# A folded one-batch layout for a perceiver layer, with gate and up weights that are not transposed

## Chip, cores and metric

The kernel runs on the 8 cores of one Trainium2 chip. The cores exchange nothing; each reads its own inputs from HBM and writes its own part of the output. The metric is the device time in microseconds of the slowest core.

## What is computed

The input `x` has 8 batches of 64 tokens of 512 numbers, in float32. Of the context only the first 64 tokens count. The layer has three parts, each added to `x` behind a layer norm:

```
x = x + xattn(layernorm(x), ctx)      # autocorrelation attention
x = x + attn(layernorm(x))            # k, v summed over tokens
x = x + ffn(layernorm(x))             # quantised feed-forward

xattn: Q, K, V = projections; corr = irfft(rfft(Q) * conj(rfft(K))).mean(-1)
       w, idx = top_k(corr, 4); w = softmax(w)
       out = sum over k of w_k * roll(V, idx_k);  out @ Wo + bo
attn:  q, k = q/|q|, k/|k|;  out = q * sum_t(k * v);  out @ W_out + b_out
ffn:   h = silu(xq @ gate_q.T) * (xq @ up_q.T);  out = quant(h) @ down_q.T
```

`fp4_quant_dequant` works on blocks of 16 inputs: the scale is the block's largest magnitude over 6, each value is divided by it, rounded to the grid 0, 0.5, 1, 1.5, 2, 3, 4, 6, and multiplied back. It is applied to the tokens, to `h` and to all three weight matrices (gate and up 1408x512, down 512x1408), at run time.

## The kernel before

Two cores share two batches. Both hold the 128 tokens of the pair as 128 partitions of 512 numbers and compute everything up to `h` twice; in the last product each makes its own half (`OUT_D` = 256) of the output columns.

Nothing is scheduled automatically. Each engine has a hand-written program, a string of stage names that it works off strictly in order: `LOADS` for the DMA queue, `PE_ORDER`, `ACT_ORDER`, `DVE_ORDER`, `POOL_ORDER`. Semaphores connect them.

Weights of the feed-forward come in pieces into a ring of `NRAW` = 8 buffers `raw`: pieces 0 to 10 are 128 rows of gate beside the same rows of up (128x1024), pieces 11 to 14 are parts of down (768 or 640 columns). A piece `i` goes through these stages:

- `R` (VectorE, L567) largest magnitude of each block, `C` (L570) the scale, `V` (L607) its reciprocal, `Z` (L611) the reciprocal's sign and rounding.
- `N` (GpSimd, L400) multiplies the piece by the reciprocals.
- `A` (ScalarE, L518 or L507) a square that bends the numbers so that one addition of a large constant rounds them to the grid.
- `S` and `T`, add and subtract the constant: on VectorE (L578, L581) or, for the pieces in `POOL_ROUND`, on GpSimd (L404, L408) with an extra `B` on ScalarE (L512).
- `W` (GpSimd, L416) multiplies by the scales.
- `t`, two for each piece: TensorE transposes the 128x128 squares (L821) into PSUM and ScalarE copies them to `wgu` or `wd` (L422), since a product contracts over partitions and the inputs of a row lie along it.

The tokens and `h` go through lower-case stages of the same kind, `r c v n a s d m`. Their small arrays `amx_x`, `scl_x`, `rcp_x` lie in SBUF. Gate and up are multiplied in four chunks of columns (`g0 u0` to `g3 u3`, L967), `h` is quantised and transposed by chunk (`hT`), and the last product `dn` (L986) follows by chunk.

Ahead of that stands the attention: a Fourier transform of the normed tokens (`xdft`), `k`, `q`, `v`, the swapped copy `ks`, products and their sums by head (`prod`, `spec`), correlation (`corr`), the four largest lags and their softmax (`topk`, `topi`, `topw`), the gains (`ab`), the inverse transform (`ot`), the projection `y`; then norm b (`lnb`), `kk`, `vv`, `qT`, `kvT`, norms (`kn`, `qn`), `z`, norm c (`lnc`). The three norms call one helper `rsqrt` (L554 to L560). `wkk`, `wvv`, `wqq` are loaded into the buffers of `wk`, `wv`, `wq` once these have been used. A `fill` stage (L876) multiplies zeros into a bank that nobody reads.

The helper that adds a product's passes:

```
for k in range(KT):
    if ready(k):
        pe.wait_ge(*ready(k))
    ins = pe.matmul(dst, a[:, k, :], w_sb[w][:, k, cols], start=not biased and k == 0,
                    stop=k == KT - 1)
```

A float32 matmul of the program is two matmul records in the trace (each with its weight load), a transpose is one. "Bank" is a PSUM bank; `last_bank` is one of them.

## Time and profile before

| | us |
|---|---|
| median of 3 runs (133.63 to 134.59) | 134.34 |
| span of the profiled execution, slowest core | 132.7 |
| what lies around the span (134.34 - 132.7) | 1.6 |
| spans of the 8 cores | 129.4 to 132.7 |
| TensorE busy | 115.1 |
| VectorE busy | 108.7 |
| GpSimd busy | 77.6 |
| ScalarE busy | 54.6 |

The profiled execution has no time of its own beside its span: the 1.6 us are worked out against the median of the runs. All times in the trace count from the span's start. A busy share is an average; TensorE's includes idle matmuls and matmuls that wait in the array at half the clock.

### The profile page before, as it was taken

To read this page: it belongs to the slowest core of one execution; us is meant where nothing else is said; L and a number is where in the kernel's file an instruction comes from. 1 tells how busy PE (TensorE), PEld (TensorE's weight loads), DVE (VectorE), ACT (ScalarE), POOL (GpSimd) and SP (SyncE) were. 2 spreads that over 40 slices of the span, in tenths; PEclk is the share of its full clock that TensorE was granted. 3 is DMA by queue.
4 is the path that set the end of the run, shared out by engine and by line. 5 is a ranking of instruction groups with operands and counts; after the bars stand their busy time and mean duration, and the time that the engine had idled before them with its cause. 6 is when DMAs were issued, how large, how long until landed. Compare 5 with 4: busy or idle time off the path is not lost.

```text
span 132.7 us, 1572 instructions; the slowest of 8 cores (129.4 to 132.7 us)
## 1 busy us (share of the span) xinstructions
PE 115.1 (87%) x506; PEld 82.6 (62%) x506; DVE 108.7 (82%) x180; ACT 54.6 (41%) x98; POOL 77.6 (58%) x46
## 2 busy tenths in 40 slices
PE   6669999969599971999999999529999997998991
PEld 7655647823588841344798899425435446887991
DVE  0521796799996599997999999999998999999931
ACT  4001307801554632246632091647615454373530
POOL 1005145698452999199749956195999199580300
PEclk9999999999977997569888888875888888888888
DMA  4899999899999993000040048200000000000001
GB/s 157 189 325 290 304 336 343 96 326 347 348 338 314 342 373 138 0 0 0 15 151 0 0 127 223 84 0 5 0 0 2 0 0 0 0 0 0 5 0 40
DMA packets 4331, 17.31 MB, mean 130 GB/s; under 512 B 610, under 2 KB 867, under 8 KB 3299
## 3 DMA queue, kind: packets, MB, share of 16 engines
q1 hardware_dynamic: 4324, 17.22, 41.4%
q8 instruction: 4, 0.07, 0.2%
q14 instruction: 3, 0.02, 0.1%
HBM read 17.09 MB, written 0.13 MB: 130 GB/s over the span
## 4 chain that ended last, share of the span: by engine, by line
PE 54%; DVE 29%; issue 10%; DMA 4%; SPq 1%; ACT 0%; DVEq 0%
PE bank L815 18%; PE bank L967 7%; PE bank L821 5%; PE bank L849 5%; PE last_bank L986 5%; DMA ctx_sb<-in_ctx 4%; PE bank L933 3%; PE bank L909 3%; PE bank L839 2%; DVE xn L675 2%; DVE h_sb L581 2%; DVE xn L650 2%; DVE h_sb L574 2%; DVE scl L570 2%; DVE h_sb L578 2%
## 5 line engine op out<-in xcount | busy, mean ns | idle before, releaser
L400 POOL TENSOR_TENSOR raw<-raw,rcp 128x1024 f32<-128x1024 f32 (+2 forms) x15 | 27.2, 1814 | 33.1 <-DVE rcp L611 33.0
L416 POOL TENSOR_TENSOR raw<-raw,scl 128x1024 f32<-128x1024 f32 (+2 forms) x15 | 28.1, 1878 | 8.2 <-DVE raw L581 7.9
L967 PE MATMUL bank<-wgu,xqT 128*128 128x512 f32 (+2 forms) x64 | 24.8, 549 | 0.0
L567 DVE TENSOR_REDUCE amx<-raw 128x64 f32<-128x1024 f32 (+2 forms) x15 | 16.6, 1107 | 7.0 <-DMA raw<-in_w_gate_up 7.0
L967 PEld LDWEIGHTS bank<-wgu,xqT 128*128 128x128 f32 x64 | 13.0, 230 | 9.4 <-issue 8.9
L821 PE MATMUL bank<-early_sb,raw 128*128 128x128 f32 x110 | 17.4, 305 | 0.0
L821 PEld LDWEIGHTS bank<-early_sb,raw 128*128 128x128 f32 x110 | 14.8, 156 | 2.7 <-issue 2.0
L422 ACT ACTIVATE wgu<-bank 128x512 f32<-128x512 f32 x22 | 12.4, 592 | 5.2 <-PE bank L821 5.1
L404 POOL TENSOR_TENSOR raw<-raw,vb 128x1024 f32<-128x1024 f32 (+1 forms) x5 | 10.9, 2185 | 4.4 <-ACT vb L512 4.4
L518 ACT ACTIVATE va<-raw 128x1024 f32<-128x1024 f32 (+2 forms) x10 | 9.5, 946 | 6.8 <-POOL raw L400 3.5
L581 DVE SCALAR_TENSOR_TENSOR raw<-va,raw 128x1024 f32<-128x1024 f32 (+2 forms) x10 | 11.2, 1119 | 0.1
L578 DVE SCALAR_TENSOR_TENSOR raw<-va,raw 128x1024 f32<-128x1024 f32 (+2 forms) x10 | 11.1, 1114 | 0.0
L408 POOL TENSOR_TENSOR raw<-vb,raw 128x1024 f32<-128x1024 bf16 (+1 forms) x5 | 10.3, 2062 | 0.2
L849 PE MATMUL bank<-bias_sb,pick_sb 1*128 1x256 f32 (+1 forms) x16 | 9.5, 708 | 0.0
L821 PE MATMUL bank<-early_sb,xn 128*128 128x128 f32 x8 | 1.9, 382 | 7.4 <-DVE xn L650 4.0
L876 PE MATMUL bank<-idle 128*128 128x128 f32 x30 | 6.9, 412 | 1.0 <-POOL idle L390 1.0
L607 DVE RECIPROCAL rcp<-scl 128x64 f32<-128x64 f32 (+2 forms) x15 | 7.6, 506 | 0.1
L876 PEld LDWEIGHTS bank<-idle 128*128 128x128 f32 x30 | 6.3, 311 | 2.1 <-issue 1.1
L611 DVE TENSOR_SCALAR rcp<-rcp 128x64 f32<-128x64 f32 (+2 forms) x15 | 6.8, 452 | 0.1
L876 PE MATMUL last_bank<-idle 128*128 128x128 f32 x44 | 6.8, 307 | 0.0
L986 PE MATMUL last_bank<-wd,hT 128*128 128x128 f32 x44 | 6.8, 310 | 0.0
L876 PEld LDWEIGHTS last_bank<-idle 128*128 128x128 f32 x44 | 6.3, 221 | 0.8 <-issue 0.8
(120 smaller groups left out, 195.7 us busy)
## 6 DMA issues: line engine op xcount, KB each, us to landing
raw<-in_w_gate_up SPq DMA_DIRECT2D x11, 512.0 KB, 13.9
wk<-in_Wk SPq DMA_DIRECT2D x1, 1024.0 KB, 9.5
wq<-in_Wq SPq DMA_DIRECT2D x1, 1024.0 KB, 13.4
wv<-in_Wv SPq DMA_DIRECT2D x1, 1024.0 KB, 15.9
wo<-in_Wo SPq DMA_DIRECT2D x1, 1024.0 KB, 23.9
wk<-in_Wkk SPq DMA_DIRECT2D x1, 1024.0 KB, 17.5
wv<-in_Wvv SPq DMA_DIRECT2D x1, 1024.0 KB, 10.9
wq<-in_Wqq SPq DMA_DIRECT2D x1, 1024.0 KB, 14.4
```

The source lines that it names most:

```text
L400: pool.tensor_tensor(blocks(piece(i)), blocks(piece(i)), per_block(rcp[:, i % NI, :], i), ALU.mult).then_inc(s["pool_norm"], 1)
L416: pool.tensor_tensor(blocks(piece(i)), blocks(piece(i)), per_block(scl[:, i % NS, :], i), ALU.mult).then_inc(s["pool_w"], 1)
L422: return act.activation(dst, src, ACT.Copy)
L567: return mark(dve.tensor_reduce(dst, blocks(data), AX_X, ALU.max, apply_absolute_value=True))
L578: return mark(dve.scalar_tensor_tensor(data, bend, GRID, data, ALU.add, ALU.add))
L581: return dve.scalar_tensor_tensor(data, bend, GRID, data, ALU.add, ALU.subtract)
L815: ins = pe.matmul(dst, a[:, k, :], w_sb[w][:, k, cols], start=not biased and k == 0, stop=k == KT - 1)
L821: ins = pe.transpose(dst[:, j * P:(j + 1) * P], src, ident)
L849: pe.matmul(dst[:, 0:cols.stop - cols.start], pick_sb[0:1, picked, :], bias_sb[0:1, row, cols], start=True, stop=False)
L876: pe.matmul(dst[:, 0:P], idle[:, :], idle[:, :], start=True, stop=True)
L967: ins = pe.matmul(dst[:, 0:w], xqT[:, k, :], wgu[:, "gu".index(st), k, a:a + w], start=k == 0, stop=k == KT - 1)
L986: ins = pe.matmul(dn[:, r * P:(r + 1) * P], hT[:, j, :], wd[:, j, r * P:(r + 1) * P], start=(st, i) == dns[0] and j == a // P, stop=(st, i ...
```

## The change

Each core now has one batch, 64 tokens, and no work is done twice but the quantising of the weights: every core quantises all of gate, up and down. The 64x512 tokens are folded into 128 partitions of 256 numbers: partition 64*h + t holds half h of token t. Sums over a whole token therefore need the partner partition, which a matmul with the matrix `pair` adds (`pair0` to `pair2`, and `norm`).

- Products write the two halves of their columns to partitions 0 to 63 and 64 to 127 (`product`): 8 matmuls of 256 columns each, with 64 columns of weights, whose results stand below one another.
- Gate and up are laid out by the host so that partition 32*g + b holds input block b (of 32) of the g-th quarter of a half's rows. A quantisation block is 16 neighbouring numbers of a partition as before, and `W` writes it into `wgu[p, e, column]`, e the place in the block: a strided write. There is no `t` stage for the 11 gate and up pieces. A product of one e contracts over the 32 blocks only, so `gu` is 16 e x 2 halves x 4 groups = 128 matmuls of 32 rows, 64 weight columns and 352 columns, each group into its own bank. They are one stage behind `W10`, not four chunks.
- The tokens' transposes for it, `xq0` and `xq1`, are 64 matmuls of 64 columns with 32 weight columns each.
- Down has 5.5 pieces of 1024 columns instead of 2.75: 16.5 in all instead of 13.75. `t` has 11 stages instead of 30, `NRAW` is 11, and a `raw` buffer comes free with `W` instead of `t`. `dn` is 6 stages, 22 matmuls of 256 columns.
- `Z` is gone. `amx`, `amx_x`, `scl_x`, `rcp_x` and the steps of the norms lie in PSUM (`small`). `topi` and `topw` are replaced by `match_replace` (L658) and one masked product (L662).
- `bqc` and the broadcast load `bout_bc` are gone (the biases come as rows and through matmuls of 2 partitions), `wkk`, `wqq` and `wvv` have buffers of their own.
- 13 `fill` stages with 55 matmuls; before 8 stages with 37. The number behind @ in `PE_ORDER` is the bank.

```diff
-NB = P // SEQ
-SHARE = CORES * NB // BATCH
-OUT_D = D // SHARE
+NH = 2
+HALF = D // NH
...
-NRAW = 8
+NRAW = 11
...
-POOL_ROUND = (1, 3, 6, 9, 12)
+POOL_ROUND = (2, 5, 8, 12)
...
-    piece0 rows early ctx piece1 wk x late bqc wq piece2 wv piece3 bout piece4 wo piece5 wkk piece6 piece7 wvv
+    piece0 x early ctx rows piece1 wk late wq piece2 piece3 wv piece4 wo piece5 piece6 wkk piece7 wqq piece8 wvv
...
+        small = stack.enter_context(nc.psum_tensor("small", [P, 512], F32))
+        amx = [small[:, i * PCOLS:(i + 1) * PCOLS] for i in range(2)]
...
-                    sp.wait_ge(s["pe_wt"], 2 * (u - NRAW) + 2)
+                        sp.wait_ge(s["pool_w"], i - NRAW + 1)
...
-                    pool.tensor_tensor(blocks(piece(i)), blocks(piece(i)), per_block(scl[:, i % NS, :], i),
+                    dst = blocks(piece(i))
+                    if i < NGU:
+                        dst = wgu[:, :, i * PCOLS:(i + 1) * PCOLS].rearrange("p e c -> p c e")
+                    pool.tensor_tensor(dst, blocks(piece(i)), per_block(scl[:, i % NS, :], i),
...
+            def product(dst, aT, w, biased=True):
+
+                for k in range(KT):
+                    h, j = divmod(k, PER)
+                    for c in range(NH):
+                        ins = pe.matmul(dst[c * 64:c * 64 + 64, 0:HALF], aT[:, j * P + h * 64:j * P + h * 64 + 64],
+                                        w_sb[w][:, k, c * HALF:(c + 1) * HALF],
+                                        start=k == 0 and not biased, stop=k == KT - 1)
...
+                    for e in range(8):
+                        for g in range(G):
+                            ins = pe.matmul(dst[32 * g:32 * g + 32, e * 64:(e + 1) * 64], blocks(xq[:, :])[:, :, 8 * i + e],
+                                            ident[0:64, 0:64], start=True, stop=True)
...
-                elif st in ("g", "u"):
+                elif st == "gu":
...
+                    for e in range(EL):
+                        if e % 8 == 0:
+                            pe.wait_ge(s["act_xq"], e // 8 + 1)
+                        if e == 0:
+                            pe.wait_ge(s["pool_w"], NGU)
+                        for c in range(NH):
+                            for g in range(G):
+                                part = slice(32 * g, 32 * g + 32)
+                                ins = pe.matmul(bank("gu", g)[64 * c:64 * c + 64, 0:2 * GW], xqT[part, e, :],
+                                                wgu[part, e, c * 2 * GW:(c + 1) * 2 * GW], start=e == 0, stop=e == EL - 1)
```

What this makes of the engines' programs is shown at three places. First TensorE, from the turned tokens (`xn` or `xq`) to the first transposes behind the first gate product. Before:

```order
L821 MATMUL bank<-early_sb,xn 128x128 x4
L821 MATMUL bank<-early_sb,raw 128x128 x4
L876 MATMUL last_bank<-idle 128x128
L967 MATMUL bank<-wgu,xqT 128x512 x8
L821 MATMUL bank<-early_sb,raw 128x128 x8
```

Now (`pool` is the five banks):

```order
L781 MATMUL pool<-idle 128x128 x10
L878 MATMUL pool<-early_sb,xq 32x64 x64
L894 MATMUL pool<-wgu,xqT 64x352 x128
L917 MATMUL pool<-early_sb,raw 128x128 x4
L781 MATMUL pool<-idle 128x128
```

Four transposes and a first chunk of 8 matmuls have become 64 small matmuls and one stage of 128.

Then VectorE from the first stage `u` (gate times up) on. Before, where the work on pieces stands between the steps of `h`:

```order
L781 TENSOR_TENSOR h_sb<-bank,silu 128x512
L567 TENSOR_REDUCE amx_x<-h_sb 128x32
L570 TENSOR_SCALAR scl_x<-amx_x 128x32
L570 TENSOR_SCALAR scl<-amx 128x48
L638 RECIPROCAL rcp_x<-scl_x 128x32
L567 TENSOR_REDUCE amx<-raw 128x40
L574 SCALAR_TENSOR_TENSOR h_sb<-h_sb,rcp_x 128x512
L607 RECIPROCAL rcp<-scl 128x48
L578 SCALAR_TENSOR_TENSOR raw<-va,raw 128x768
```

Now, from the last step `m` of the large part of `h` to the last `m` of the small part, behind which only `out` stands:

```order
L581 TENSOR_TENSOR h_sb<-h_sb,small 128x528
L506 TENSOR_SCALAR scl<-small 128x32
L535 RECIPROCAL rcp<-scl 128x32
L509 SCALAR_TENSOR_TENSOR raw<-va,raw 128x1024
L513 SCALAR_TENSOR_TENSOR raw<-va,raw 128x1024
L509 SCALAR_TENSOR_TENSOR raw<-va,raw 128x1024
L513 SCALAR_TENSOR_TENSOR raw<-va,raw 128x1024
L509 SCALAR_TENSOR_TENSOR raw<-va,raw 128x512
L513 SCALAR_TENSOR_TENSOR raw<-va,raw 128x512
L509 SCALAR_TENSOR_TENSOR h_sb<-va,h_sb 128x176
L513 SCALAR_TENSOR_TENSOR h_sb<-va,h_sb 128x176
L581 TENSOR_TENSOR h_sb<-h_sb,small 128x176
```

The rounding of the last three pieces (14, 15, 16) now stands behind the large part of `h` and ahead of the small one's.

Last GpSimd, from the last four `W` of gate and up to the first of down (`wgu` as output is the strided write; in the program before all outputs are `raw`):

```order
L372 TENSOR_TENSOR raw<-vb,raw 128x1024
L364 TENSOR_TENSOR raw<-raw,rcp 128x1024
L382 TENSOR_TENSOR wgu<-raw,scl 128x64x16 x3
L364 TENSOR_TENSOR raw<-raw,rcp 128x1024 x3
L382 TENSOR_TENSOR raw<-raw,scl 128x1024
```

`gu` waits for the last of the three `wgu` rows, which 22 operations `N` and `W` and three pairs `S`, `T` lead up to.

## Rows read from the trace of the kernel before

**Rows 1.** The page: busy time of the engines, and DMA rate in 40 slices.

```profile
PE 115.1 (87%) x506; PEld 82.6 (62%) x506; DVE 108.7 (82%) x180; ACT 54.6 (41%) x98; POOL 77.6 (58%) x46
GB/s 157 189 325 290 304 336 343 96 326 347 348 338 314 342 373 138 0 0 0 15 151 0 0 127 223 84 0 5 0 0 2 0 0 0 0 0 0 5 0 40
```

**Rows 2.** The chain that ended last, in time: start us, us, what.

```profile
30.81 2.12 DVE hits L715
...
34.14 0.25 DVE wsh L734
...
42.80 3.47 PE bank L815 x16
...
55.60 8.96 PE bank L815 x16
...
86.23 2.31 DVE xn L650
...
90.75 9.16 PE bank L967 x16
...
99.94 0.70 DVE h_sb L781
...
130.10 0.42 DVE out_sb L785
```

**Rows 3.** Groups by line: busy us, mean ns of one, idle time before.

```profile
L821 PE MATMUL bank<-early_sb,raw 128*128 128x128 f32 x110 | 17.4, 305 | 0.0
L422 ACT ACTIVATE wgu<-bank 128x512 f32<-128x512 f32 x22 | 12.4, 592 | 5.2 <-PE bank L821 5.1
```

**Rows 4.** VectorE in time: start us, us, operation.

```profile
38.39 1.21 DVE L567 TENSOR_REDUCE amx<-raw 128x64 f32<-128x1024 f32 x1
39.52 1.21 DVE L578 SCALAR_TENSOR_TENSOR raw<-va,raw 128x1024 f32<-128x1024 f32 x1
...
47.59 1.84 DVE L557 SCALAR_TENSOR_TENSOR tmp<-mv,inv_root 128x1 f32<-128x1 f32 x1
...
51.47 1.00 DVE L675 TENSOR_SCALAR xn<-bank,mv,inv_root 128x256 f32<-128x256 f32 x2
...
77.58 0.16 DVE L557 SCALAR_TENSOR_TENSOR tmp<-mv,inv_root 128x1 f32<-128x1 f32 x1
...
79.91 2.12 DVE L675 TENSOR_SCALAR xn<-x_sb,mv,inv_root 128x512 f32<-128x512 f32 x1
```

**Rows 5.** DMA: an issue with KB and us to landing, and one stretch of a us.

```profile
bout_bc<-in_b_out SPq DMA_DIRECT2D x1, 256.0 KB, 20.0
24.00:25.00 1.00, 1.00 (x6) 0.90 (x5) 1.00 (x4) 0.98 (x2) 0.62 (x1) 1.00 0.87 76
```

**Rows 6.** GpSimd in time.

```profile
47.27 2.15 POOL L408 TENSOR_TENSOR raw<-vb,raw 128x1024 f32<-128x1024 bf16 x1
49.49 1.93 POOL L416 TENSOR_TENSOR raw<-raw,scl 128x1024 f32<-128x1024 f32 x1
```

**Rows 7.** TensorE in time: start us, us, weights' rows*columns, columns.

```profile
9.92 3.78 PE L849 MATMUL bank<-bias_sb,pick_sb 1*128 1x256 f32 x6
...
28.98 0.41 PE L886 MATMUL last_bank<-late_sb,pbd 128*32 128x64 f32 x4 [1.30 <-DVE pbd L694]
29.32 3.70 PE L815 MATMUL bank<-wv,ch 128*128 128x512 f32 x8
...
67.06 1.11 PE L942 MATMUL last_bank<-rkind,kf 128*128 128x2 f32 x8
...
75.55 3.32 PE L821 MATMUL bank<-early_sb,raw 128*128 128x128 f32 x24
...
100.78 8.58 PE L967 MATMUL bank<-wgu,xqT 128*128 128x512 f32 x16
```

**Rows 8.** Stretches: us, PE, PEld, DVE, ACT, POOL busy, granted clock, DMA.

```profile
52.00:56.00 4.00, 3.51 (x7) 1.68 (x8) 4.00 (x6) 1.54 (x4) 1.56 (x1) 0.50 0.00 2
...
100.00:104.00 4.00, 4.00 (x15) 2.18 (x14) 3.93 (x7) 1.50 (x3) 2.65 (x2) 0.81 0.00 0
```

More of the change, by code:

```diff
@@ L16 @@
 BF16 = mybir.dt.bfloat16
-U32 = mybir.dt.uint32
 ALU = mybir.AluOpType
@@ L167 @@
-    prod2 prod3 spec1 Z2 spec2 R3 topk0 topi0 topk1 topi1 topi2 topw0 C3 topw1 topw2 topw3 V3 Z3 R4 o0 C4 o1 V4
-    Z4 R5 S2 C5 T2 statsb0 R6 statsb1 statsb2 V5 lnb0 lnb1 C6 lnb2 lnb3 Z5 lnb4 lnb5 S4 R7 V6 T4 C7 Z6 V7 R8 S5
-    Z7 T5 kn0 kn1 C8 kn2 kv kn3 kn4 V8 R9 Z8 S7 aT0 T7 aT1 R10 qn0 qn1 qn2 C9 qn3 z0 statsc0 z1 statsc1 statsc2
-    V9 lnc0 lnc1 Z9 lnc2 lnc3 lnc4 r0 c0 C10 v0 n0 V10 s0 Z10 d0 m0 S8 R11 C11 T8 V11 R12 Z11 R13 C12 S10 T10
-    V12 Z12 u0 r1 c1 C13 v1 R14 n1 V13 S11 Z13 T11 s1 C14 d1 m1 u1 V14 r2 c2 S13 Z14 v2 n2 T13 s2 d2 S14 m2 u2
@@ L172 @@
-    r3 c3 T14 v3 u3 n3 r4 c4 s3 d3 v4 n4 m3 s4 d4 m4 out
+    R0 statsa0 statsa1 C0 V0 lna0 lna1 lna2 R1 C1 V1 S0 lna3 lna4 lna5 lna6 T0 S1 R2 C2 V2 prod0 prod1 spec0
+    spec1 R3 C3 topk0 topk2 V3 topk1 R4 topk3 C4 V4 topk4 topk5 T1 o0 o1 R5 S3 T3 statsb0 C5 statsb1 V5 lnb0
+    lnb1 lnb2 R6 lnb3 lnb4 lnb5 lnb6 S4 T4 C6 V6 R7 R8 C7 V7 R9 kv S6 norm1 norm0 norm2 norm3 norm4 T6 norm5 C8
+    V8 aT S7 T7 z R10 statsc0 statsc1 C9 V9 lnc0 lnc1 R11 C10 lnc3 V10 R12 lnc2 lnc4 lnc5 lnc6 S9 T9 r0 C11 V11
@@ L173 @@
+    c0 v0 n0 R13 s0 d0 m0 S10 T10 C12 V12 C13 V13 R14 R15 C14 V14 R16 S11 T11 S13 T13 C15 V15 u0 u1 r1 c1 v1 n1
+    r2 c2 v2 n2 s1 d1 m1 C16 V16 S14 T14 S15 T15 S16 T16 s2 d2 m2 out
 """
 POOL_ORDER = """
-    N0 N1 W0 S1 T1 W1 N2 N3 N4 S3 W2 T3 W3 N5 N6 W4 N7 W5 xbout N8 S6 T6 W6 N9 W7 N10 S9 W8 T9 W9 N11 W10 N12
-    N13 W11 S12 T12 N14 W12 W13 W14
+    N0 N1 W0 N2 N3 S2 W1 T2 N4 W2 N5 W3 N6 S5 N7 W4 T5 N8 W5 W6 N9 S8 W7 T8 N10 W8 W9 W10 N11 N12 N13 W11 S12
+    T12 N14 W12 N15 W13 W14 N16 W15 W16
@@ L335, in by_pool @@
             return sum(v in POOL_ROUND for v in range(u + 1))
-        def turned_to(u, part):
-            if u < NPAIR:
-                return wgu[:, part, :, u * P:(u + 1) * P]
-            r, half = divmod(u - NPAIR, 2)
-            first, n = piece_blocks(u)[part]
-            first += DOWN_PARTS[half][0]
-            return wd[:, first:first + n, r * P:(r + 1) * P]
+        bends, before = {}, [0, 0]
+        for st, i in stages(ACT_ORDER):
+            if st == "A" and i not in POOL_ROUND or st == "a":
+                bends[st, i] = tuple(before)
+                before[st == "a"] += 1
         block = stack.enter_context(nc.Block())
@@ L864, in _ @@
+                    turned(dst, src, fwd).then_inc(s[done], 1)
                 elif st == "fill":
                     pe.wait_ge(s["pool_idle"], 1)
[L867 to L876 removed]
+                    b = placed[st, i]
@@ L910, in _ @@
                                         late_sb[:, C_INV + i * P:C_INV + (i + 1) * P],
-                                        start=i == 0 and k == 0, stop=i == 1 and k == KT - 1)
+                                        start=i == 0 and j == 0, stop=i == 1 and j == PER - 1)
                     if i:
```

1022 lines of the change are left out of this document (492 added, 530 removed).

## The prediction

> **What bounds the kernel now.** I read the busy times first, then the chain, then each engine in time. TensorE is busy 87% and VectorE 82% [rows 1], but an average hides the stages. The chain [rows 2], with VectorE in time beside it [rows 4], shows one long dependent path: the softmax weights `wsh` are there at 34.4 us, the tokens of norm b at 52.5, of norm c at 82.0, the quantised tokens at 88.5, the first gate chunk ends at 99.9, and `out` ends at 130.5. So 88.5 us go by before the feed-forward's first product, and 42 from there to the end. Three things stretch the path.
>
> First, VectorE is held up while GpSimd works. A step on one number per partition takes 0.16 us at 77.58 and 1.84 at 47.59, where GpSimd is in an operation from 47.27 to 49.4 [rows 4, 6]. `xn` from SBUF (512 columns) takes 2.12 us, the same operation twice from a bank with 256 columns 1.00 for both. The chain meets six such stalls by my count (`hits`, two small steps near 48 to 51, one near 78, `xn` at 79.91, `xn` at 86.23), some 1.5 us each.
>
> Second, products of 128 tokens. Third, the transposed weights: 110 transposes of raw pieces and 22 copies of 0.59 us [rows 3]; they fill waits before 88 us, but stand between the gate chunks after it.
>
> DMA bounds only the start. From the third slice on it moves about 0.33 MB a us; one dip to 96, with the DMA engines 0.87 busy at 76 GB/s, falls where the broadcast of `b_out` lands (its landing took 20.0 us) [rows 1, 5].
>
> **Part by part.** Prices of one: VectorE on 1024 columns 1.13 us from start to start, on 256 about 0.43 (an estimate between a quarter of that and the 0.50 of `xn`), a step on one number 0.16 to 0.2 [rows 4]; ScalarE 0.4 to copy 256 columns (an estimate from 0.59 for 512 [rows 3]); GpSimd 1.93 for `N` and `W`, 2.15 for `S` and `T` [rows 6]; TensorE at the clock of 0.81, the level of the second half [rows 8], 0.54 us for a record of 512 columns (8.58/16) [rows 7], so 0.36 for 352, and 0.138 for a record of 128 by 128 (3.32/24), of which the load alone sets as much (1.11/8 with 2 moving columns).
>
> *Loads.* By the sizes of the arrays 17.9 MB. By cumulated bytes `wk` lands at 12.8 us, `late` at 13.5, `wq` near 17, piece 4 at 24, `wvv` at 42.4, piece 9 at 44. Separate buffers and no broadcast take about 3 us and one stop away.
>
> *Attention to `wsh`.* `k` starts at 13.4 behind the bias and idle matmuls, at half the clock. A record of 256 columns costs up to 0.47 there (3.78 for the equal of eight [rows 7]), 16 of them 7.5; two column halves at once half of that. As a part should meet the higher clock I take 3.4; in series it would be up to 4 more. `k` ends at 16.8. Four records of `xdft` 0.9, copy of `k`, `ks` and its copy, bias: `q` starts at 20.2 and ends at 22.5 (2.3, between half and full clock). `prod` and `spec` 1.7: 24.2. Correlation and copy 0.7: 24.9, which `R3` (24.2 to 25.4) covers. Then `topk0`, `topk2` 0.5, `V3` 0.5, `topk1` 0.1, `R4` 1.1, mask 0.4, `C4 V4` 0.7, three small steps 0.5 and 0.4 of hand-offs: `wsh` at 29.6. The 2.12 of `hits` goes; the masked product reads two SBUF operands and may still be held up to 1.9.
>
> *To norm b.* Weights turned and copied 0.6, `ab` 0.6, two `o` 0.8, `ot` 0.8 past them, copy 0.4: 32.8. `y` is 16 records of 256 columns, which took 3.47 for two halves of 128 tokens [rows 2]; halves at once 1.8 to 2.1. So 34.7, then `R5 S3 T3`, queued behind the second `o`, end at 35.1; stats 0.6, `C5 V5` 0.6, partner sums and two small steps 0.5, `R6` 1.1, four small steps, 0.5 for `xn`: 39.0 against 52.5.
>
> *To norm c.* `kk`, `qq`, `vv` at 2.1 each with 0.5 of bias: 47.1 (before, 16 records of 512 took 8.96 at half clock [rows 2, 8]). `kv` 0.4, `S6 T6` 2.3, five small steps 1.0, `C8 V8` 0.6, `aT` 0.5: 52.1; `z` 2.1: 54.2. All of them wait for the one ahead in VectorE's order. Between its norm steps VectorE has `S7 T7 R10 V9 R11 V10 R12`, some 8 us: `xn` at 61.8. `S9 T9` 2.3, quantising with `V11 R13` inside: last `m0` at 68.9 against 88.5. This part gives 19.6 us.
>
> *GpSimd.* From 28.3 on it has no gap: 17 `N` and `W` at 1.93 and six `S`, `T` at 2.15 make 45.7, `W10` ends at 74.0 if the strided write costs nothing. Bounds: nothing, or, as no row has such a write, twice the operation, 11 x 1.93 = 21 us more; I take nothing, as the output is one of three streams.
>
> *Turning the tokens.* 64 matmuls, 128 records, 32 weight and 64 moving columns. Four records with such sizes took 0.41 and the next began 0.34 after the first [rows 7]; half of 0.138 is 0.069. 8.8 us, where four transposes and their copy stood before. It ends at 77.7, so `W10` is hidden by 3.7 us; that cover goes first if GpSimd is slower.
>
> *Gate and up.* 128 matmuls, 256 records, each streams 352 columns at 0.36: 92 us one after the other. Fewer rows do not shorten a record: with one row, the 6 bias records (1024 columns in two passes) cost the full 3.78 [rows 7]. No row of before has two matmuls in different parts of the array. From below the weight loads of 64 columns set the pace, 0.069 each: 17.7 us; from above 92. I take the lower end, since the four row blocks share neither rows nor banks, the two column halves write to other partitions, and streaming in eight blocks would need only 11.5. It ends at 95.4. Before, the two gate-up streams of the first halves alone took 9.2 and 8.6.
>
> *Tail.* Silu 0.6, `u` 1.05, quantising 528 columns 3.8 with 176 between (1.2): the large `m` ends 7 us behind. Then `S14 T14` (0.3 of `C16 V16` ahead) to 9.6, `S15 T15` to 13.1 since ScalarE's square has only one `va`, `S16 T16` to 15.0, the small part 16.2; `W15`, `W16` on GpSimd 16.0; last transposes, copies, `dn5` and `out` 19.5, the store 1.9: 21.4 us. Against 99.9 to the end, 30.6, this is 9 us less, as no chunks follow.
>
> The idle matmuls end behind a wait each; 55 x 2 records x 0.138 is 15 us, laid in waits; I charge nothing, and 1 us if one stage is late. What they cost if the wait is gone is their own time, at most 2.8 for the ten ahead of `xq`.
>
> Sum: 68.9 + 8.8 + 17.7 + 21.4 = 116.8 of span, against 132.7. For hand-offs between engines, which my steps round away, 1.6; for what lies around the span 1.6 (134.34 against 132.7). 120.0 us.
>
> The Trainium skill speaks against the largest term. Its page "TensorE: Matmul & The Clock Gate", in "Part 3: Packing small matmuls — row/col tiling", says that matmuls start and end strictly in program order; that is the second rival below. No row here shows it. By the same part's measurement, 3.07 times for four row blocks at 512 columns, the gate product would take an estimated 30 us and the total come to 132.
>
> The Trainium skill, page "SBUF — State Buffer", section "Who interferes with whom", says that a VectorE operation with at most one SBUF input, outside the two-port modes, does not wait for GpSimd. The trace agrees so far: `xn` from a bank 0.50, from SBUF 2.12 [rows 4]. If it did not hold in the new places, some ten stalls of 1.5 would come back, 15 us.
>
> **The rivals.**
>
> 1. *Row blocks in parallel, column halves not*, as both halves read the same 32 partitions. Then 64 records per row block x 0.36 = 23 us; or row blocks only partly overlap, up to 30. For it: a row block has one place to read from. Against it: nothing in these rows. 125 to 132; I write 127.
>
> 2. *Strict order; slower.* Each matmul is two passes on one block. The second must wait for the first, and whatever stands behind it waits too, so only the second pass of one and the first of the next overlap: 128 x 0.36 = 46.2 us, 28.5 more. 148.5 us. VectorE can't use the time, since in its order `S14` to `T16` stand behind `u0`. It decides from 32 us for the product on (17.7 and the 14.3 by which 120.0 lies under 134.3). For it: records of one matmul stand together in the trace; against it: nothing in these rows.
>
> 3. *The strided write doubles `W`.* `W10` at 95.2, 17.5 past the tokens: 137.5 us. It decides where `W` costs more than 1.93 + (3.7 + 14.3)/11 = 3.6 us. Against it: the time of a GpSimd operation here does not follow its kind of operand much (1.93, 2.15).
>
> 4. *Cold clock or stalls.* TensorE now waits more, and the clock stood at 0.50 from 52 to 56, behind its wait for norm b [rows 8]. A product at half clock costs 3.4 instead of 1.8 to 2.1; three of them and the turning of the tokens (8.8, up to 11) make 6 to 8 more. Against it: the idle matmuls stand in these waits. 127 us.
>
> 5. *It does not do what it says*: blocks run one after another. 92.4 - 17.7 and 7 products x 1.8: 207 us.
>
> **How the numbers follow.** Forecast 0.50 (own range 113 to 124), rival 1 0.17, 4 0.12, 2 0.15, 3 0.04, 5 0.02. The range 113 to 132 holds the forecast, 1 and 4, 0.79. Of rival 1 a part ends near 132. A measurement of this kernel tells about 1% from no change. Faster by over 1%: 0.50 + 0.17 + 0.12 = 0.79, less 0.01 for rival 1's end: 0.78; same 0.02 (the ends of rivals 1 and 3); slower 0.20.
>
> **What would show it.** In the profile after: `gu`'s records start 0.07 us apart and the stage takes 16 to 19 us (0.09: rival 1; 0.18: rival 2). `wgu<-raw,scl` on GpSimd 1.9 us. No VectorE operation on one number over 0.3 us. `m0` ends by 67 to 72. Behind `gu` 20 to 23 us to the end. The forecast is wrong if the stage `gu` is over 30 us, or if `W10` ends after the tokens are turned.

## The result, and the profile after

The changed kernel takes **121.67 us** (median of 4 runs, 121.43 to 121.89), the kernel before 133.99 in the same session: ratio 0.909, 95% interval 0.904 to 0.913. The forecast was 120.0 with a range of 113 to 132. The total is near, but the stages are not: three large terms were wrong and cancelled. Some executions are slower, with one half of the cores over 1% longer than the other at a lower clock or the whole over 1.5% above the fastest; ratios leave them out, medians count all.

The page of the changed kernel, to be held against [rows 1]: span, busy times, granted clock and DMA rate in 40 slices.

```profile
span 119.5 us, 2045 instructions; the slowest of 8 cores (113.5 to 119.5 us)
...
PE 87.3 (73%) x784; PEld 58.6 (49%) x784; DVE 82.2 (69%) x152; ACT 44.4 (37%) x73; POOL 80.7 (67%) x48
...
PEclk9999999985955898559968998555589888859999
...
GB/s 125 195 297 301 321 332 351 332 322 347 333 365 317 355 343 328 319 318 144 156 0 9 79 3 0 0 5 0 5 0 5 3 0 0 0 5 0 0 0 44
```

VectorE went from 108.7 us busy to 82.2 and TensorE from 115.1 to 87.3, while GpSimd rose only from 77.6 to 80.7, so the work was not merely moved. The DMA dip of [rows 5] is gone: from the third slice to the eighteenth none is under 297. The cores' spans differ by 6.0 us, where before they differed by 3.3 (129.4 to 132.7); the clock row shows several stretches of half clock. The time is that of the slowest core, here core 1, and everything below is read there unless said otherwise.

What TensorE waited for on core 1: us in total, times, longest.

```profile
PE pool L878 <- DVE xq L576: 9.6, 1, 9.6
...
PE pool L894 <- POOL wgu L382: 1.2, 1, 1.2
```

The first is the wait for the quantised tokens, the second one in which the gate product waits for the last gate-up weights `W10`. The forecast had a cover of 3.7 us there.

TensorE in time on core 1 from the projection `y` to norm c, in the form of [rows 7] and with the stages of [rows 2]:

```profile
36.81 3.44 PE L753 MATMUL pool<-wo,oT 128*64 128x256 f32 x16 [0.56 <-ACT oT L388]
...
41.30 1.36 PE L781 MATMUL pool<-idle 128*128 128x128 f32 x10
44.53 0.41 PE L847 MATMUL pool<-early_sb,xn 128*128 128x128 f32 x2 [1.87 <-DVE xn L626]
...
45.92 2.96 PE L753 MATMUL pool<-wkk,xT 128*64 128x256 f32 x16
...
49.96 3.68 PE L753 MATMUL pool<-wqq,xT 128*64 128x256 f32 x16
...
54.20 1.95 PE L753 MATMUL pool<-wvv,xT 128*64 128x256 f32 x16
```

The three last product rows are equal work. `wvv` takes 1.95 us, `wqq` 3.68: the half clock, 1.2 instead of 2.4 GHz. The records of a product also tell it without the clock column: one lasts 379 ns at the full clock and 634 at half. Core 0, whose span is 6 us shorter, beside core 1 (records: min/median/max ns, first and last start):

```profile
L753 PE MATMUL pool<-wqq,xT x16: 379/379/430, 46.6 to 48.2; 128*64 128x256 f32 x16
```

```profile
L753 PE MATMUL pool<-wqq,xT x16: 634/634/689, 50.0 to 53.0; 128*64 128x256 f32 x16
```

From first to last start a product takes 1.57 us at the full clock and 3.05 at half. In the eight cores `k` met the half clock in five, `qq` in two, and `y`, `kk` and the product with `W_out` met it wholly or in part in all. For `k` this is read from the time of the records. The clock column says 0.50 there on cores 2, 5 and 6; on cores 1 and 4, whose clock entries begin only at 19.4 and 17.2 us, it says 1.00 although the records take as long.

The gate product and the turning of the tokens, on core 1 (records: min/median/max ns, first and last start), and the gate product's weight loads in time:

```profile
L878 PE MATMUL pool<-early_sb,xq x128: 286/311/321, 79.2 to 82.6; 64*32 64x64 f32 x128
```

```profile
L894 PE MATMUL pool<-wgu,xqT x256: 454/530/845, 84.0 to 95.9; 32*64 32x352 f32 x128
L382 POOL TENSOR_TENSOR wgu<-raw,scl x11: 1952/1966/2132, 16.3 to 81.9; 128x1024 f32<-128x1024 f32 x11
```

```profile
84.66 0.30 PEld L894 LDWEIGHTS pool<-wgu,xqT 32*64 32x64 f32 x8 [0.28 <-issue]
85.25 0.30 PEld L894 LDWEIGHTS pool<-wgu,xqT 32*64 32x64 f32 x8 [0.29 <-issue]
```

256 records of 352 columns take 12.34 us (84.05 to 96.39), each lasting some 0.5 us: they run eight at a time. The loads come in bursts of eight, which start 0.587 us apart here at the half clock, take 0.30 us and leave 0.29 in between. The loads therefore do not set the pace, the streaming of eight records does. 32 bursts of 0.587 would be 18.8 us. The stage takes less, since the clock came back:

```profile
core 1: us, PE busy (x) PEld busy (x) DVE busy (x) ACT busy (x) POOL busy (x), PEclk, DMA share, GB/s
84.00:86.00 2.00, 1.95 (x32) 1.13 (x40) 1.90 (x4) 0.23 (x1) 2.00 (x2) 0.50 0.04 8
86.00:88.00 2.00, 2.00 (x48) 1.02 (x40) 2.00 (x3) 1.14 (x2) 2.00 (x2) 0.58 0.00 0
88.00:90.00 2.00, 2.00 (x64) 1.14 (x56) 1.28 (x2) 1.91 (x3) 2.00 (x2) 1.00 0.00 0
```

The count of records in 2 us, 32 at 0.50 and 64 at 1.00, is the clock again. `W` with its strided write takes 1.97 us, against 1.93 for a contiguous one in [rows 6].

### The profile page after: what moved, and what is told of

It is laid out like the page before. It is cut to its first block and busy times, and to the rows that moved or that the text cites. A ratio compares the mean times of both kernels' runs of the same rounds, so it can differ in the third digit from the quotient of the medians.

```text
span 119.5 us, 2045 instructions; the slowest of 8 cores (113.5 to 119.5 us)
## 1 busy us (share of the span) xinstructions
PE 87.3 (73%) x784; PEld 58.6 (49%) x784; DVE 82.2 (69%) x152; ACT 44.4 (37%) x73; POOL 80.7 (67%) x48
## 5 line engine op out<-in xcount | busy, mean ns | idle before, releaser
L364 POOL TENSOR_TENSOR raw<-raw,rcp 128x1024 f32<-128x1024 f32 (+1 forms) x17 | 31.9, 1880 | 22.9 <-DVE rcp L535 22.9
L382 POOL TENSOR_TENSOR wgu<-raw,scl 128x1024 f32<-128x1024 f32 x11 | 21.7, 1987 | 5.1 <-DVE raw L513 5.1
L503 DVE TENSOR_REDUCE small<-raw 128x64 f32<-128x1024 f32 (+1 forms) x17 | 19.7, 1172 | 4.4 <-DMA raw<-in_w_gate_up 4.4
L509 DVE SCALAR_TENSOR_TENSOR raw<-va,raw 128x1024 f32<-128x1024 f32 (+1 forms) x13 | 15.2, 1172 | 7.6 <-ACT va L472 7.6
L781 PE MATMUL pool<-idle 128*128 128x128 f32 x110 | 19.0, 328 | 1.9 <-POOL lags L360 1.0
L781 PEld LDWEIGHTS pool<-idle 128*128 128x128 f32 x110 | 17.0, 234 | 4.5 <-issue 3.2
L472 ACT ACTIVATE va<-raw 128x1024 f32<-128x1024 f32 (+1 forms) x13 | 12.9, 993 | 10.2 <-DVE raw L513 4.4
L513 DVE SCALAR_TENSOR_TENSOR raw<-va,raw 128x1024 f32<-128x1024 f32 (+1 forms) x13 | 15.3, 1180 | 0.3
L382 POOL TENSOR_TENSOR raw<-raw,scl 128x1024 f32<-128x1024 f32 (+1 forms) x6 | 10.7, 1785 | 4.5 <-DVE raw L513 4.5
L894 PE MATMUL pool<-wgu,xqT 32*64 32x352 f32 x256 | 12.3, 549 | 1.2 <-POOL wgu L382 1.2
L535 DVE RECIPROCAL rcp<-scl 128x64 f32<-128x64 f32 (+1 forms) x17 | 9.2, 540 | 1.3
## 6 DMA issues: line engine op xcount, KB each, us to landing
raw<-in_w_gate_up SPq DMA_DIRECT2D x11, 512.0 KB, 21.4
w_first<-in_Wv SPq DMA_DIRECT2D x1, 1024.0 KB, 16.4
```

The source lines that it names most:

```text
L364: pool.tensor_tensor(blocks(piece(i)), blocks(piece(i)), per_block(rcp[:, i % NI, :], i), ALU.mult).then_inc(s["pool_norm"], 1)
L382: pool.tensor_tensor(dst, blocks(piece(i)), per_block(scl[:, i % NS, :], i), ALU.mult).then_inc(s["pool_w"], 1)
L472: act.activation(va[:, 0:data.shape[1]], data, ACT.Square, scale=BEND)\
L503: return mark(dve.tensor_reduce(dst, blocks(data), AX_X, ALU.max, apply_absolute_value=True))
L509: return mark(dve.scalar_tensor_tensor(data, bend, GRID, data, ALU.add, ALU.add))
L513: return dve.scalar_tensor_tensor(data, bend, GRID, data, ALU.add, ALU.subtract)
```

## The experiments

All ratios are to the kernel before, with 95% intervals. Each edit is on the changed kernel unless it says otherwise.

**The order of the gate product, and its halves.** Two kernels ask what made the records run beside one another. In the first, all 16 e of one block of the array stand behind one another:

```diff
-                    for e in range(EL):
...
-                        for c in range(NH):
-                            for g in range(G):
+                    pe.wait_ge(s["act_xq"], 2)
+                    pe.wait_ge(s["pool_w"], NGU)
+                    for c in range(NH):
+                        for g in range(G):
+                            for e in range(EL):
```

> The 128 gate-up matmuls of the kernel after in another order: all 16 matmuls of one 32-row, 64-column block behind one another, then the next block's. The same matmuls, results and waits otherwise (all of xqT is waited for first). Theory A (records overlap only with neighbours that use another block, as the engine starts them in order): the stage streams block by block, 16 x 2 x 0.36 us in each of eight, some 92 us instead of 12.3; total 195 to 205 us. Rival B (the engine looks ahead and starts whatever block is free): the stage stays below 20 us, total 121 to 130 us. Between them, a look-ahead over part of a block's 32 records would give 50 to 80 us for the stage.

Measured: 243.6 us. The gate product alone takes 134.4 us, from 84.7 to 219.2. The loads in time, around the end of the first block, and a stretch:

```profile
100.61 0.23 PEld L892 LDWEIGHTS pool<-wgu,xqT 32*64 32x64 f32 x1 [0.36 <-issue]
101.19 0.28 PEld L892 LDWEIGHTS pool<-wgu,xqT 32*64 32x64 f32 x3 [0.36 <-issue]
101.78 0.28 PEld L892 LDWEIGHTS pool<-wgu,xqT 32*64 32x64 f32 x2 [0.30 <-issue]
```

```profile
140.00:180.00 40.00, 40.00 (x77) 15.66 (x76) 0.00 (x0) 0.00 (x0) 0.00 (x0) 0.50 0.00 0
```

One record now starts where eight started before, 0.587 us apart at the half clock. The same matmuls, on the same data, are 11 times slower by their order alone (the theory's 92 us were for the clock of 0.81). The clock stayed at 0.50 for over 100 us although TensorE's row says busy throughout.

The order is not kept strictly, though. At each of the seven changes of block, four times in a row, two records start within 0.06 us of each other. If nothing but the last record of a block ran beside the first of the next, the stage would take 249 steps of 0.587, 146.2 us; with four such pairs at each change it takes 256 - 28 = 228 steps, 133.8, and 134.4 were measured. So the next block's first records get past up to three that still stand ahead of them, which is far too little to help in this order. That each pair has one record of either block is inferred; the trace does not name the block.

In the second the two column halves of a group stand next to each other (`for g` outside `for c`), so that neighbours share their 32 rows:

> The kernel after with the two column halves of a row group behind one another (for g, for c) instead of all four row groups of one half and then of the other (for c, for g). The eight records of a pass are still in eight blocks. Theory A (all eight blocks stream at once, whatever their order within the eight): the stage takes 12 to 13 us as before, total within 0.5% of the kernel after, 121 to 122.5 us. Rival B (two halves of the same rows share a path and only the order hid it): the stage takes 16 to 25 us, total 126 to 134 us.

Measured: 121.04 us, ratio 0.903 (0.898 to 0.909), the gate product 12.3 us on the slowest core: no difference. The forecast's first rival, that halves share a path, is refuted.

**The small arrays.** Only their place is changed:

```diff
-        small = stack.enter_context(nc.psum_tensor("small", [P, 512], F32))
+        small = sb("small", [P, 424])
```

> The kernel after with the small arrays (block maxima, token scales and reciprocals, the norms' middle steps) in SBUF instead of PSUM; the same operations. Theory A (VectorE's operations with two SBUF inputs or a double-rate SBUF copy wait while GpSimd works): steps on one number and the scales of pieces take 1 to 2 us where GpSimd is busy, VectorE's busy time rises from 82 to 100 us or more, total 8 to 16 us more, 129 to 138 us. Rival B (the stalls of the kernel before came from its own longer operations, not from where the arrays lie): 121 to 123 us.

Measured: 135.44 us, ratio **1.012** (1.007 to 1.017). The whole gain of the change hangs on this line. VectorE's groups in this kernel, and the same in the changed one:

```profile
L506 DVE TENSOR_SCALAR scl<-small 128x64 f32<-128x64 f32 x16 | 10.8, 676 | 0.1
L614 DVE SCALAR_TENSOR_TENSOR rs<-small,rho 128x1 f32<-128x1 f32 x3 | 3.8, 1269 | 0.1
...
L563 DVE TENSOR_TENSOR xn<-xn,small 128x256 f32<-128x256 f32 x1 | 1.8, 1819 | 0.0
```

```profile
L506 DVE TENSOR_SCALAR scl<-small 128x64 f32<-128x64 f32 x16 | 3.4, 211 | 0.1
...
L614 DVE SCALAR_TENSOR_TENSOR rs<-small,rho 128x1 f32<-128x1 f32 x3 | 0.5, 157 | 0.1
...
L563 DVE TENSOR_TENSOR xn<-xn,small 128x256 f32<-128x256 f32 x1 | 0.4, 420 | 0.0
```

The operations on two arrays (`L614`, `L563`) cost 1.1 to 1.4 us more each when both lie in SBUF, and `L506`, which has one input, 0.46 us more on average, 7.4 in sixteen. VectorE is busy 98.6 us instead of 82.2. One step with GpSimd idle, the same one beside GpSimd, in this kernel on core 1:

```profile
15.37 0.16 DVE L614 SCALAR_TENSOR_TENSOR rs<-small,rho 128x1 f32<-128x1 f32 x1
...
42.99 1.94 POOL L382 TENSOR_TENSOR wgu<-raw,scl 128x1024 f32<-128x1024 f32 x1
43.15 1.79 DVE L614 SCALAR_TENSOR_TENSOR rs<-small,rho 128x1 f32<-128x1 f32 x1
```

The step ends with GpSimd's operation (44.94 and 44.93 us). The sixteen `L506` of 64 columns divide the same way: eight take 0.16 to 0.20 us where GpSimd is idle for all or nearly all of the step, eight take 0.61 to 2.11 beside its operations. The average hides this. The page "SBUF — State Buffer" of the Trainium skill, in "Who interferes with whom", names both: two SBUF inputs, and a `tensor_scalar` whose operands let it use both ports. Here the trace agrees.

Does the kernel before gain as much from the same edit? It got its arrays of maxima, scales and temporaries in a PSUM bank and one rotating bank fewer:

```diff
-    BANKS = 5
+    BANKS = 4
...
-        tmp = sb("tmp", [P, 3])
+        tmp = small[:, 256:259]
```

> The kernel before, with its small arrays (maxima, scales, reciprocals of pieces and tokens, temporaries of the routing) in a bank of PSUM and one rotating bank fewer; the batches, the gate-up form, the orders and the reads of the 128x704 arrays are untouched. The first experiment on this showed that the changed kernel without this part loses 13.8 us (121.7 to 135.4). Theory (the two gains are separate: small arrays out of SBUF free the shared port in both kernels alike): VectorE busy falls from 108.7 to 90-96 us, y done at 38 or earlier instead of 42.8, time 122 to 127 us, ratio 0.91 to 0.95. Rival (before has too much other waiting, its vector steps read two arrays of SBUF anyway and its chain hangs on TensorE's turnings and the 17.7 us gate-up stage, so the gain needs the change of form): 129 to 133 us, ratio 0.965 to 0.99.

Measured: 129.74 us, ratio 0.969 (0.961 to 0.977). The rival holds, with one reserve: what the bank fewer costs was not measured. VectorE's busy time falls nearly as far as the theory said, from 108.7 to 96.5 us in this row, but the time by 4.3 us only:

```profile
PE 107.1 (85%) x506; PEld 76.1 (60%) x506; DVE 96.5 (76%) x180; ACT 54.3 (43%) x98; POOL 76.4 (60%) x46
```

So the two parts of the change need each other. Everything but the place costs 1.2% (0.7 to 1.7), the place alone gives 3.1%, together they give 9.1%. A likely reason is that with one batch a core the chain runs through VectorE's small steps at nearly every point, while before TensorE's products and turnings stood beside them; no run shows it. Nor does a run split the rest of the change (one batch a core, the missing transposes, the loads) into its parts.

**The idle matmuls, first all of them.** The changed kernel without its 55:

```diff
-    fill108@0 ctx@0 pair0@1 y0@2 fill204@3 k@3 xdft@4 ks@0 fill302@1 q@1 fill403@3 corr@3 v@0 fill504@4 wT@4
+    ctx@0 pair0@1 y0@2 k@3 xdft@4 ks@0 q@1 corr@3 v@0 wT@4
...
```

> The kernel after without its 55 idle matmuls in 13 stages; nothing else is changed. Theory A (the clock): waits of TensorE ahead of the products then pass in idleness, and products behind them run at a granted clock of 0.50 instead of 0.8 to 1.0. The products y, kk, qq, vv, z take 3.0 to 3.7 us each instead of 2.0 to 3.7, and the gate-up product 14 to 19 us instead of 12.3; total 3 to 8 us more, 125 to 130 us. Rival B (they change nothing, as the products after the long waits are at 0.50 anyway): 121 to 122 us. Rival C (they stand in the way): 119 to 121 us.

Measured: ratio 0.912 (0.907 to 0.917) against 0.909 (0.904 to 0.913), no difference that these runs can tell. The ratio is of three executions, 122.05 to 122.52 us. Three others took 125.9 to 126.4, and whether the idle matmuls keep such executions away is not shown. In the three, as they were placed, the 55 bought next to nothing.

**ScalarE's order.** In the changed kernel the softmax's `exp` stands behind the copy of `v` and starts at 29.45, though its input is ready at 27.03; here the two change places.

```diff
-    ... A2 B2 v exp warmsqrt wT ...
+    ... A2 B2 exp v warmsqrt wT ...
```

> ScalarE's order alone: the softmax's exp stands ahead of the copy of v. In the changed kernel exp waited till 29.45 for v's copy although negm was ready at 27.03 and B2 had ended at about 27.7. Theory (that order costs the attention part 1.5 us, since wsh, y and all behind it follow): exp at about 27.8, wsh done 30.6 to 31 instead of 32.3, y end 38.5 instead of 40.2, time 119.8 to 120.6 us, ratio 0.893 to 0.899. Rival (v's copy or the weights' order is late next: ot needs v's product too, and pieces' work on VectorE fills the gap): within 0.4 us of the changed kernel, 121.2 to 122.0.

As a base beside it the unchanged kernel ran again:

> The changed kernel unchanged, as a base for the small differences of this call: 121.2 to 122.0 us, ratio 0.904 to 0.913.

Measured: 120.70 us, ratio 0.893 (0.884 to 0.903) from three executions; the base 121.35 us, 0.913 (0.907 to 0.918) from five. `exp` starts as soon as ScalarE is free:

```profile
25.79 1.15 ACT L462 ACTIVATE vb<-vb,late_sb 128x1024 bf16<-128x1024 bf16 x1
26.85 0.33 ACT L428 ACTIVATE ex<-lags,negm 16x64 f32<-16x64 f32 x1
28.69 0.38 ACT L388 ACTIVATE vf<-pool 128x256 f32<-128x256 f32 x1 [1.51 <-PE pool L753]
```

The last record of `y` starts at 38.5 at the latest among the cores, in the base at 40.1; the latest `m0` is 77.7 instead of 78.1. Between `y` and `m0` 1.1 of the 1.6 us were lost again in this trace; on its two slowest cores `kk` or `qq` stood at half clock (3.05 us from first to last start). Up to `y` the mechanism is as the theory said. That the edit helps is shown, its worth is not settled: 2.6 us by the two ratios and 0.65 by the two medians, with the theory's 1.1 to 1.9 between them.

**The clock ahead of the gate product.** TensorE waits 9.6 us for the tokens. With 50 instead of 10 idle matmuls there:

```diff
-    z@3 fill1004@0 pair2@0 fill1110@4 xq0@4 xq1@2 gu0@0
+    z@3 fill1004@0 pair2@0 fill1150@4 xq0@4 xq1@2 gu0@0
```

> 40 more idle matmuls ahead of the turning of the tokens (50 instead of 10, 0.223 us each at full clock, 11.2 us in all), so that TensorE is busy from 67.1 to about 78.3 where it sat idle for 9.7 us and its clock fell to 0.50 until 88 us. Theory (the half clock that the idle stretch leaves is paid in the turning and the first third of the gate-up stage): turning 3.65 us to 2 us, granted clock at 80 to 88 us 0.8 or more instead of 0.50, gate-up stage 12.34 us to 9.5-11 us, time 118.8 to 120.5 us, ratio 0.885 to 0.899. Rival (the clock is granted for so much work in all, so that what is held here is taken back in the gate-up stage or the down part, or the gate-up stage waits for W10 anyway): 121.0 to 122.5 us, with the granted clock down to 0.5 to 0.8 later in the stage.

Measured: 121.37 us, ratio 0.906 (0.900 to 0.913), not to be told from the base: the rival. TensorE in time and two stretches, slowest core:

```profile
67.52 11.41 PE L781 MATMUL pool<-idle 128*128 128x128 f32 x100
79.63 2.34 PE L878 MATMUL pool<-early_sb,xq 64*32 64x64 f32 x128 [0.70 <-DVE xq L576]
84.41 0.79 PE L894 MATMUL pool<-wgu,xqT 32*64 32x352 f32 x8 [2.44 <-POOL wgu L382]
```

```profile
82.00:84.00 2.00, 0.00 (x0) 0.00 (x0) 1.79 (x6) 0.60 (x1) 1.72 (x2) 1.00 0.00 0
84.00:88.00 4.00, 3.59 (x56) 2.40 (x64) 3.90 (x6) 1.03 (x1) 4.00 (x4) 0.57 0.00 0
```

The turning did fall from 3.65 to 2.34 us, and what it gave became a longer wait for `W10`, 2.44 us instead of 1.2. In that wait TensorE did nothing, and the gate product met the half clock as before.

**`W10` and the tokens both early.** VectorE's order is changed: `C9 V9` ahead of norm c's statistics, `C11 V11 R13` behind `m0 S10 T10`, with 44 idle matmuls ahead of the turning.

```diff
-    V8 aT S7 T7 z R10 statsc0 statsc1 C9 V9 lnc0 ... S9 T9 r0 C11 V11 c0 v0 n0 R13 s0 d0 m0 S10 T10 C12
+    V8 aT S7 T7 z C9 V9 R10 statsc0 statsc1 lnc0 ... S9 T9 r0 c0 v0 n0 s0 d0 m0 S10 T10 C11 V11 C12
```

> VectorE's order so that W10 and the tokens are both early: C9 V9 ahead of norm c's statistics (GpSimd waited 1.24 us for them at 67.6), C11 V11 R13 behind the last m0 and S10 T10, and 44 idle matmuls instead of 10 ahead of the turning. Theory (holding the clock bought nothing in the run with 50 idle matmuls because the gate product then waited for W10, and the clock fell in that wait): m0 at 77.9 instead of 79.1, W10 end at 82.6 instead of 83.9 in the slowest core, gate product from 82.7 and at 10 to 11.5 us, time 118.3 to 120.2 us, ratio 0.883 to 0.897. Rival (the gate-up stage takes 12 us at any clock that it is granted, since the clock falls at its start whatever was ahead): the start 1.3 us earlier is all, 120.0 to 120.7 us.

Measured: 119.50 us, ratio 0.895 (0.891 to 0.900), inside what the theory said, but not for its reason: `W10` ended at 83.0 on the slowest core, where the base has 83.0 as well and the theory 82.6; there TensorE still waited 2.4 us and the product took 11.9 us. On two cores it took 9.73, which no core had shown before. Core 0, one of these two, and core 2, the slowest:

```profile
80.01 9.73 PE L894 MATMUL pool<-wgu,xqT 32*64 32x352 f32 x256 [1.64 <-POOL wgu L382]
```

```profile
83.14 11.94 PE L894 MATMUL pool<-wgu,xqT 32*64 32x352 f32 x256 [2.42 <-POOL wgu L382]
```

The wait ahead of the product divides the cores without exception: 1.6 and 1.7 us on the two with 9.73, 2.4 us on the six others, where it took 11.5 to 13.1. On the two the idle matmuls had run on for 0.7 to 0.8 us after the tokens were there, so that the turning was later and the wait for `W10` shorter. Idle matmuls that overrun cost nothing while `W10` is later still.

**Idle matmuls where they count.** Those ahead of `k` taken out, more of them behind `v`, and ahead of norm b's partner sums and `xT`:

```diff
-    ... y0@2 fill204@3 k@3 ... v@0 fill504@4 wT@4 ... y1 fill601@0 pair1@0 fill705@4 xT@4
+    ... y0@2 k@3 ... v@0 fill510@4 wT@4 ... y1 fill602@0 pair1@0 fill712@4 xT@4
```

> Idle matmuls moved: the four ahead of k taken out (k's first record stood 0.7 to 2.2 us later with them than in the run without idle matmuls: 13.0 to 14.9 against 12.7 to 13.3), and more of them in the waits ahead of the softmax weights (10 instead of 4), norm b's partner sums (2 instead of 1) and the turned tokens (12 instead of 5). Theory (the attention part is late because its products meet the half clock, first to last record 3.05 us instead of 1.57, and because idle matmuls stand ahead of k): k starts at 12.8 to 13.4 in all cores, kk and qq at 1.6 to 2.2 in most, z 2 to 3 us earlier, time 118.8 to 120.2 us, ratio 0.886 to 0.898. Rival (the clock falls in these products whatever stands ahead of them): kk 2.4 to 3.05 and qq 3.05 in half of the cores as now, 120.3 to 122.0 us, 1 us at most from k's start.

Measured: **117.94 us**, ratio 0.882 (0.878 to 0.886), 3.4 us less than the base by the medians, 4.1 by the ratios: the theory, and a little more. On the slowest core, to be held against the fence on core 1 above:

```profile
38.10 2.92 PE L781 MATMUL pool<-idle 128*128 128x128 f32 x24
41.33 0.41 PE L847 MATMUL pool<-early_sb,xn 128*128 128x128 f32 x2 [0.31 <-DVE xn L626]
...
42.73 1.95 PE L753 MATMUL pool<-wkk,xT 128*64 128x256 f32 x16
...
45.23 1.95 PE L753 MATMUL pool<-wqq,xT 128*64 128x256 f32 x16
```

The idle matmuls now end 0.3 us before `xn` is there, where TensorE had stood 1.87 us, and `kk` and `qq` run at the full clock in all eight cores. The cores' spans lie within 3 us (112.2 to 115.2) instead of 6. The product with `W_out`, with a wait of 3.1 us shortly ahead of it, stays at half clock, wholly in five cores and partly in three. `k`, without its idle matmuls, starts at 12.8 to 13.6 us instead of 13.0 to 14.5, but takes 3.0 us from first to last start in all eight cores, where three had 1.57: the four had not been useless, only too dear for the slowest core.

**Together.** The edits of the sixth kernel (`exp` first), of the eighth (idle matmuls moved, without the six more behind `v`) and of the ninth (`W10` and the tokens early), then the same with three more groups of idle matmuls: behind `v`, ahead of the key-value row, and between the turning and the gate product.

> The three edits together as a version meant to beat both kernels: exp ahead of v, the idle matmuls moved as in the eighth experiment (without the ones behind v), the orders of the ninth. If each gives what its theory says and they add: 0.7 to 1.5 + 1.5 to 2.5 + 1.2 to 2.5 us less, 115.5 to 118.3 us, ratio 0.862 to 0.883. If only the starts move (k 1 us, exp 0.7, W10 1.3): 118.3 to 119.5 us.

Measured: ratio 0.874 (0.866 to 0.882), in the middle of the first case, but from two executions alone (115.92 and 117.65 us). Of the four outside it three took 116.07 to 119.33 us and one 156.41, for which there is no explanation.

```diff
-    ... fill504@4 wT@4 ... fill805@1 kvT@1 ... xq1@2 gu0@0
+    ... fill508@4 wT@4 ... fill818@1 kvT@1 ... xq1@2 fill1405@4 gu0@0
```

> The tenth kernel with idle matmuls in the three stretches where its TensorE still stood before a product at half clock: 8 instead of 4 behind v (ahead of the product with Wo), 18 instead of 5 ahead of the key-value row (ahead of the product with W_out), and 5 between the turned tokens and the gate product (1.6 us of waiting there). Theory (what TensorE did just before a product decides at which clock it runs): the product with W_out at 1.57 us from first to last record instead of 2.5 to 3.05, gate product under 9.5 us in all cores instead of in half of them, time 114.5 to 117 us, ratio 0.855 to 0.875. Rival (the clock is only moved: a product later in the chain, the down part's transposes or the gate product, gets the half clock instead): 116.5 to 118.5 us, ratio 0.872 to 0.885, with the gate product at 11 to 12.6 us in more cores than now.

Measured: **113.85 us** (113.48 to 114.50), ratio **0.855** (0.850 to 0.859). It beats both kernels, by some 7.5 us the changed one. Slowest core, TensorE in time and a stretch of the gate product:

```profile
50.50 4.26 PE L781 MATMUL pool<-idle 128*128 128x128 f32 x36
55.00 0.58 PE L864 MATMUL pool<-rkind,kv 128*128 128x2 f32 x4 [0.23 <-DVE rkind L704]
...
56.25 1.95 PE L753 MATMUL pool<-wout,aT 128*64 128x256 f32 x16
```

```profile
76.42 1.38 PE L781 MATMUL pool<-idle 128*128 128x128 f32 x10
78.17 1.15 PE L894 MATMUL pool<-wgu,xqT 32*64 32x352 f32 x24 [0.37 <-POOL wgu L382]
```

```profile
80.00:82.00 2.00, 2.00 (x64) 1.44 (x56) 1.90 (x4) 1.14 (x2) 2.00 (x2) 1.00 0.03 8
```

The product with `W_out` runs at the full clock in all cores, and the gate product takes 10.1 to 10.6 us in all of them, against 11.9 to 12.9 in the changed kernel (the expectation's 9.5 was from first to last start; that came to 9.6 to 10.0). The rival, a clock that is only moved, is refuted: from the gate product to the end of the span it takes 22.5 to 23.7 us from core to core, against 22.5 to 23.2 before, which gives back half a us at most. Products ahead still meet the half clock: `k` in all eight cores, `y` wholly or in part in six, `v` in two.

## Why the prediction was right, and where it was not

The direction was right, and two of its reasons are shown by runs: VectorE's stalls go (with them back the gain is gone), and the gate product overlaps in eight blocks (without that it takes 134.4 us). The third, half the token work, was not taken apart. That the total came within 1.7 us is luck: one term was 10.2 us too small and two were 10.6 too large. Of the signs that the forecast named, three failed: `m0` by 67 to 72, a gate stage of 16 to 19 us, and `W10` ready ahead of the turned tokens. Point by point, slowest core, us from the start:

| step | forecast | measured | off |
|---|---|---|---|
| `k` ends | 16.8 | 18.0 | +1.2 |
| `wsh` | 29.6 | 32.3 | +2.7 |
| `y` ends | 34.7 | 40.2 | +5.5 |
| norm b's tokens | 39.0 | 44.4 | +5.4 |
| `vv` ends | 47.1 | 56.1 | +9.0 |
| last `m0` | 68.9 | 79.1 | +10.2 |
| turning | 8.8 | 3.65 | -5.2 |
| wait for `W10`, hand-offs | 0 | 1.3 | +1.3 |
| gate product | 17.7 | 12.3 | -5.4 |
| from there to the end | 21.4 | 23.1 | +1.7 |
| hand-offs, a term of its own | 1.6 | in the rows above | -1.6 |
| around the span | 1.6 | 2.1 | +0.5 |

**The attention part, mis-sized by 10.2 us.** "As a part should meet the higher clock" and "halves at once 1.8 to 2.1" were the steps that failed: the forecast put the half clock on `k` and a part of `q` and gave 1.9 to 2.1 to every later product, while rival 4 had the right mechanism with 6 to 8 us and a chance of 0.12. Measured on core 1, `y` took 3.44, `kk` 2.96, `qq` 3.68 and the product with `W_out` 3.06. Taken against their 2.0 to 2.1 these are 1.4, 0.9, 1.6 and 1.0, and `v`, of which the forecast had no term on the path, was behind 1.1 more, since `exp` stood behind its copy. Together 6.0 of the 10.2. The row that the forecast set beside its 2.1 was misread too. The 8.96 us of the kernel before were called half clock, but behind the stretch of [rows 8] the clock rose:

```profile
56.00:60.00 4.00, 4.00 (x7) 1.56 (x7) 4.00 (x7) 1.54 (x2) 3.46 (x2) 0.70 0.00 0
60.00:64.00 4.00, 4.00 (x10) 1.77 (x9) 3.24 (x4) 3.15 (x6) 3.87 (x3) 0.90 0.02 4
```

Two products are in it and two column halves now run at once, so a quarter of it, 2.2, looked like the price at the half clock; `qq` took 3.68. The experiments show it from the other side: moving idle matmuls took the latest `m0` to 74.8, the last kernel to 73.2. The other 4.2 us were not taken apart; `k`'s start (four idle matmuls ahead of it; 12.8 to 13.6 without them, up to 14.5 with) and `ot` with 2.04 instead of 0.8 (1.13 in the kernel with the idle matmuls moved) are in them.

**"I charge nothing" for the idle matmuls** held for the sum and not for the place. They cost up to 1 us ahead of `k` and bought little elsewhere, as TensorE still stood idle just before the products.

**Turning and gate product, too large by 5.2 and 5.4.** The step was the lower bound "the weight loads of 64 columns set the pace, 0.069 each". No row of before had loads in different blocks, and the two rows used were of one block. Loads of different blocks overlap too (eight take 0.30 us at the half clock, one lasts 0.16 on average): 0.048 us from record to record in the gate product, 0.0285 in the turning at half clock, 0.018 at full (2.34/128). The right figure stood in the same paragraph as an argument, "streaming in eight blocks would need only 11.5". At the full clock a burst of eight takes 0.30 us (the 9.73 us product: 9.27 from first to last start, 31 steps).

**The strict order, rival 2.** The page "TensorE: Matmul & The Clock Gate" of the Trainium skill, in "Part 3: Packing small matmuls — row/col tiling", says that matmuls start and end strictly in program order. The traces agree only in part. Order does decide (134.4 us for the same work), but by strict order with two passes each the gate product would have taken rival 2's 46 us and not 12.3, and in the order by block records started in pairs at each change. The same part of the page of the Trainium skill has 3.07 times for four row blocks, which the forecast weighed, and 10.6 times for sixteen blocks of rows and columns, which was the nearer one. Here eight blocks gave 134.4/12.34 = 10.9 with the clock in it, and 8 at equal clock (eight records in 0.587 us against one).

**Rival 3** is refuted by `W` at 1.97 us. But the cover that hid it went all the same: with the turning at 3.65 us `W10` ended last. The forecast's sign that it would be wrong "if `W10` ends after the tokens are turned" was met, at a price of 1.2 us.

**VectorE's stalls** came out as forecast: no step on one number over 0.23 us, and the masked product at 1.3, where up to 1.9 was allowed for. Their estimate, some ten of 1.5 us, stands against 13.8 measured; that the two are near is in part luck, since 7.4 of the 16.4 us by which VectorE's busy time rose lie in the scales of the pieces (`L506`), which its count of stalls on the chain does not name.
